# A four-layer graph network: POOL's row gathers branch-free where an item is full, with a drain behind each, and work moved between engines

### What is the reference?

```python
x = _layernorm(x + _L0_gnn_ref(...))   # 8 heads, gates and biases from edge features
x = _layernorm(x + _L1_gnn_ref(...))   # GAT, 4 heads
x = _layernorm(x + _L2_gnn_ref(...))   # GATv2, 4 heads, batch norm
x = _layernorm(x + _L3_gnn_ref(...))   # mean of 4 heads, then a second softmax over
                                       # 1/|grad_x| of row and of column
# of every layer:
ex = jnp.exp(logits - m[dst])
out = segment_sum(ex / s[dst] * h[src], dst)
```

### Which lines change?

Row gathers: one `If` for a full item, in which eight gathers follow each other without a branch, else the gathers one by one; POOL drains behind each gather. The loads of the tile numbers on DVE (`two_tiles`, a value load into registers) move from the head of a batch to a place behind a long weighing operation of the batch before. In L3a the reciprocal of the sums is made only where it is used. In the scale pass the one-hot moves from POOL (two operations of 128x784) to ScalarE (16 `Abs` of 128x49 with a bias, one `Relu` of 128x784). In `project` the statistics run two groups ahead instead of one, the column of ones and, for layer 2, the products of the self edges go to POOL. Some semaphores are shared between stages.

```diff
-                            for j in range(i * SLOTS, (i + 1) * SLOTS):
-                                with pool.If(used > j - i * SLOTS):
-                                    pool.indirect_dma_start(out=got[:, q, j, :], out_offset=None, in_=tab,
-                                                            in_offset=bass.IndirectOffsetOnAxis(ap=rec[:, q, j:j + 1], axis=0)).then_inc(got_in[q], 16)
+                            def slot(j):
+                                pool.indirect_dma_start(out=got[:, q, j, :], out_offset=None, in_=tab,
+                                                        in_offset=bass.IndirectOffsetOnAxis(ap=rec[:, q, j:j + 1], axis=0)).then_inc(got_in[q], 16)
+                                pool.drain()
+
+                            with pool.If(used > SLOTS - 1):
+                                for j in range(i * SLOTS, (i + 1) * SLOTS):
+                                    slot(j)
+                            with pool.Else():
+                                for j in range(i * SLOTS, (i + 1) * SLOTS - 1):
+                                    with pool.If(used > j - i * SLOTS):
+                                        slot(j)
...
+                def load_tiles(b, q):
+                    dve.wait_ge(rec_in[q], (b + nb * n_pass) * 32 + 32)
+                    held(c, dve)
+                    tiles[q] = two_tiles(c, dve, meta[0:1, q, 7:8])
...
-                def weigh(b, q, i):
+                def weigh(b, q, i, following=None):
...
+                        if following:
+                            load_tiles(*following)
...
-                        v.tensor_scalar(rS[:], at(c.S, q, i, H), 1e-16, float(H), ALU.add, ALU.mult)
...
-                    if grand:
-                        v.reciprocal(rS[:], rS[:])
...
                 def mean_of_heads(q, i):
+                    v.tensor_scalar(rS[:], at(c.S, q, i, H), 1e-16, float(H), ALU.add, ALU.mult)
+                    dve.drain()
+                    v.reciprocal(rS[:], rS[:])
+                    dve.drain()
...
-                def hot(b, q):
-                    pool.wait_ge(high_in, b * QS + (q + 1))
-                    pool.wait_ge(picked_done, b * QS + (q + 1))
-                    to = hot_high[:, q % 2, :, :]
-                    nc.gpsimd.tensor_tensor(to, high[:, q % 2, :].unsqueeze(2).to_broadcast([P, BJ, T]),
-                                            tile_no[:].unsqueeze(1).to_broadcast([P, BJ, T]), ALU.subtract)
-                    pool.drain()
-                    nc.gpsimd.tensor_scalar(to, to, 0.0, None, ALU.is_equal).then_inc(high_done, 1)
...
+                        for j in range(BJ):
+                            away = nc.scalar.activation(hot_high[:, q % 2, j, :], tile_no[:], ACT.Abs, bias=minus_high[:, q % 2, j:j + 1])
+                        away.then_inc(off_done, 1)
+                        act.wait_ge(off_done, b * QS + (q + 1))
+                        nc.scalar.activation(hot_high[:, q % 2, :, :], hot_high[:, q % 2, :, :], ACT.Relu, bias=c.ones[:, 0:1], scale=-1.0).then_inc(high_done, 1)
...
-                root(0)
-                norm(0)
+                for g in range(2):
+                    root(g)
+                    norm(g)
```

More of the change, by code:

```diff
@@ L129, in build @@
         c.project_sems = tuple(Signal(sem("p_" + n)) for n in ("summed", "rooted", "scaled", "normed", "turned", "copied", "mm", "st",
-                                                               "kept", "rows", "folded", "x"))
+                                                               "kept", "rows", "folded", "x", "scored"))
         c.table_sems = [Signal(sem(f"p_out{i}")) for i in range(2)]
@@ L818, in first_tables @@
         x_in = [c.sem(f"ft_x{g}") for g in range(NG)]
-        blank, turned, copied, mm_done, rows_done, keys_done = (
-            c.sem("ft_" + n) for n in ("blank", "turned", "copied", "mm", "rows", "keys"))
-        tab_out = [c.sem(f"ft_out{i}") for i in range(2)]
+        blank = c.sem("ft_blank")
+        (_, _, _, _, turned, copied, mm_done, _, keys_done, rows_done, _, _, _) = c.project_sems
+        tab_out = c.table_sems
         units = [(0, t) for t in range(T)] + [(1, t) for t in range(T)]
@@ L833, in _ @@
                 for g in range(NG):
-                    sp.wait_ge(rows_done, (g + 1) * (GT + 1))
+                    sp.wait_ge(rows_done.sem, (g + 1) * (GT + 1))
                     sp.dma_start(c.tab[0][g * GT * P:(g + 1) * GT * P, :].rearrange("(t p) r -> p t r", p=P),
-                                 st[:, g % 2, :, :]).then_inc(tab_out[g % 2], 16)
+                                 st[:, g % 2, :, :]).then_inc(tab_out[g % 2].sem, 16)
                 for i in range(2):
-                    sp.wait_ge(tab_out[i], 16 * ((NG + 1 - i) // 2))
+                    sp.wait_ge(tab_out[i].sem, 16 * ((NG + 1 - i) // 2))
             @block.tensor
@@ L846, in turn @@
                     if u >= 2:
-                        pe.wait_ge(copied, u - 1)
-                    nc.tensor.transpose(pX[u % 2][:, 0:F], (xn if natural else c.X)[:, t, :], c.ident[:]).then_inc(turned, 1)
+                        pe.wait_ge(copied.sem, u - 1)
+                    nc.tensor.transpose(pX[u % 2][:, 0:F], (xn if natural else c.X)[:, t, :], c.ident[:]).then_inc(turned.sem, 1)
                 turn(0)
@@ L853, in _ @@
                         turn(u + 1)
-                    pe.wait_ge(copied, u + 1)
+                    pe.wait_ge(copied.sem, u + 1)
                     if u >= BANKS:
@@ L857, in _ @@
                         if old_kind == 0:
-                            pe.wait_ge(rows_done, old_t + 2 + old_t // GT)
+                            pe.wait_ge(rows_done.sem, old_t + 2 + old_t // GT)
                         else:
-                            pe.wait_ge(keys_done, old_t + 1)
+                            pe.wait_ge(keys_done.sem, old_t + 1)
                     col, width = (Q0, 2 * F) if kind == 0 else (K0, F)
                     nc.tensor.matmul(pW[u % BANKS][:, 0:width], xT[:, u % 3, :], c.wt[:, col:col + width],
-                                     start=True, stop=True).then_inc(mm_done, 1)
+                                     start=True, stop=True).then_inc(mm_done.sem, 1)
             @block.scalar
@@ L867, in _ @@
                 for u in range(len(units)):
-                    act.wait_ge(turned, u + 1)
+                    act.wait_ge(turned.sem, u + 1)
                     if u >= 3:
-                        act.wait_ge(mm_done, u - 2)
-                    nc.scalar.copy(xT[:, u % 3, :], pX[u % 2][:, 0:F]).then_inc(copied, 1)
+                        act.wait_ge(mm_done.sem, u - 2)
+                    nc.scalar.copy(xT[:, u % 3, :], pX[u % 2][:, 0:F]).then_inc(copied.sem, 1)
             @block.vector
@@ L879, in _ @@
                     if kind == 0 and t % GT == 0 and g >= 2:
-                        dve.wait_ge(tab_out[g % 2], 16 * (g // 2))
+                        dve.wait_ge(tab_out[g % 2].sem, 16 * (g // 2))
                     if kind == 0 and t % GT == 0:
-                        v.tensor_copy(st[:].bitcast(I32)[:, g % 2, :, 2 * F], c.pos[:, g * GT:(g + 1) * GT]).then_inc(rows_done, 1)
-                    dve.wait_ge(mm_done, u + 1)
+                        v.tensor_copy(st[:].bitcast(I32)[:, g % 2, :, 2 * F], c.pos[:, g * GT:(g + 1) * GT]).then_inc(rows_done.sem, 1)
+                    dve.wait_ge(mm_done.sem, u + 1)
                     if kind == 0:
-                        v.tensor_copy(st[:, g % 2, t % GT, 0:2 * F], pW[u % BANKS][:, 0:2 * F]).then_inc(rows_done, 1)
+                        v.tensor_copy(st[:, g % 2, t % GT, 0:2 * F], pW[u % BANKS][:, 0:2 * F]).then_inc(rows_done.sem, 1)
                     else:
-                        v.tensor_copy(c.K[:, t, 0:F], pW[u % BANKS][:, 0:F]).then_inc(keys_done, 1)
+                        v.tensor_copy(c.K[:, t, 0:F], pW[u % BANKS][:, 0:F]).then_inc(keys_done.sem, 1)
+    for s in (turned, copied, mm_done):
+        s.base += 2 * T
+    keys_done.base += T
+    rows_done.base += T + NG
+    for i in range(2):
+        tab_out[i].base += 16 * ((NG + 1 - i) // 2)
 def project(c, layer):
@@ L909, in project @@
         recip = sb("recip", [P, GT * 4])
+        z = sb("z", [P, 2, GT, F]) if layer == 2 else None
+        dots = sb("dots", [P, GT * 4])
         pX = [ps(f"pX{i}", [P, 512]) for i in range(2)] if products else None
         pW = [ps(f"pW{i}", [P, 512]) for i in range(BANKS)] if products else None
-        (summed, rooted, scaled, normed, turned, copied, mm_done, st_done, kept, rows_done, folded, x_out) = c.project_sems
+        (summed, rooted, scaled, normed, turned, copied, mm_done, st_done, kept, rows_done, folded, x_out, scored) = c.project_sems
         tab_out = c.table_sems
@@ L972, in _ @@
                         pool.wait_ge(st_done.sem, st_done.base + (g + 1) * GT)
+                        if layer == 2:
+                            pool.wait_ge(kept.sem, kept.base + (g + 1) * GT)
```

(106 more changed lines are left out.)

8 lines of the change are left out of this document (3 added, 5 removed).

### What did one profiled run look like?

How to read it: one execution, slowest core, us unless ns; L and a number is a source line. 1 busy time by engine, 2 the same in 40 slices (tenths; PEclk the granted TensorE clock), 3 DMA queues, 4 the chain that set the end, 5 groups by cost and what they waited for, 6 DMA issues and landing times. The chain is left out here.

```text
span 6667.4 us, 81945 instructions
## 1 busy us (share of the span) xinstructions
PE 3242.6 (49%) x16977; PEld 2562.7 (38%) x16977; DVE 4025.8 (60%) x10164; ACT 1270.8 (19%) x3680; POOL 4041.9 (61%) x4078
## 2 busy tenths in 40 slices
PE   5595323333234334333423433344777777756663
PEld 5595223333233333333323333342333333346663
DVE  6312456666563334433657887775777777777776
ACT  2221100000003000000211111113555545520001
POOL 4555377777772777777177777724765566423334
PEclk7655666666666666766666666666988988878886
DMA  5341333333331222222022222213444444324442
GB/s 173 98 133 42 103 101 100 99 99 100 100 92 33 55 56 55 56 55 56 27 55 55 55 55 54 55 28 90 138 125 121 111 128 126 110 101 154 156 156 78
DMA packets 445496, 597.32 MB, mean 90 GB/s; under 512 B 155663, under 2 KB 344804, under 8 KB 437120
## 3 DMA queue, kind: packets, MB, share of 16 engines
q0 software_dynamic: 153200, 332.92, 19.2%
q1 hardware_dynamic: 259670, 252.95, 12.5%
q10 hardware_dynamic: 32452, 9.70, 0.6%
HBM read 495.85 MB, written 99.82 MB: 89 GB/s over the span
## 5 line engine op out<-in xcount | busy, mean ns | idle before, releaser
L1449 POOL DMA_INDIRECT L_got<-tab,L_rec x2541 | 2399.8, 944 | 787.5 <-issue 787.2
L1518 PE MATMUL L_acc<-L_wrow,ident 128*128 128x132 f32 (+1 forms) x6144 | 1159.6, 373 | 2268.8 <-DVE L_wrow L1649 2268.8
L1518 PEld LDWEIGHTS L_acc<-L_wrow,ident 128*128 128x128 f32 x6144 | 1127.3, 281 | 2307.4 <-issue 2307.4
L1518 PE MATMUL L3a_acc<-L3a_wrow,ident 128*128 128x512 f32 x2048 | 978.5, 639 | 342.2 <-DVE L3a_wrow L1638 239.5
L1449 POOL DMA_INDIRECT L3a_got<-tab,L3a_rec x847 | 805.8, 951 | 433.1 <-issue 433.1
L1518 PEld LDWEIGHTS L3a_acc<-L3a_wrow,ident 128*128 128x128 f32 x2048 | 414.8, 206 | 905.3 <-issue 759.2
L1494 ACT ACTIVATE L3a_wrow<-L3a_got,L3a_exa 128x128 f32<-128x128 f32 x2048 | 612.1, 387 | 319.0 <-DVE L3a_A L1669 318.8
L1476 ACT ACTIVATE L_ex<-L_lg 128x72 f32<-128x72 f32 (+1 forms) x192 | 48.8, 254 | 2496.5 <-DVE L_lg L1613 2496.5
L1884 PE MATMUL sc_acc<-sc_wrow,ident 128*128 128x130 f32 x2048 | 339.1, 342 | 219.5 <-DVE sc_wrow L1983 219.5
L1884 PEld LDWEIGHTS sc_acc<-sc_wrow,ident 128*128 128x128 f32 x2048 | 326.8, 254 | 226.8 <-DVE sc_wrow L1983 226.8
L1822 POOL TENSOR_TENSOR sc_hot_high<-sc_high,sc_tile_no 128x784 f32<-128x784 f32 x64 | 124.8, 1950 | 408.3 <-DVE sc_high L1954 408.3
(11 more groups left out here) (324 smaller groups left out, 5496.4 us busy)
## 6 DMA issues: line engine op xcount, KB each, us to landing
rows_d<-L3a_got SPq DMA_DIRECT2D x64, 1024.0 KB, 5.8
sc_rows<-rows_d SPq DMA_DIRECT2D x64, 1024.0 KB, 6.8
feat<-in_edge_attr SPq DMA_DIRECT2D x83, 640.0 KB, 4.1
L_got<-tab,L_rec POOLq DMA_INDIRECT x2541, 2.8
sc_low<-low_d SPq DMA_DIRECT2D x64, 512.0 KB
L3a_got<-tab,L3a_rec POOLq DMA_INDIRECT x847
edge_gate<-res ACTq DMA_DIRECT2D x83, 80.0 KB
tab<-pr_st SPq DMA_DIRECT2D x14, 462.0 KB, 3.4
```

Source lines behind the costliest of these rows:

```text
L1449: pool.indirect_dma_start(out=got[:, q, j, :], out_offset=None, in_=tab, in_offset=bass.IndirectOffsetOnAxis(ap=rec[:, q, j:j + 1], axis=0 ...
L1518: mm = nc.tensor.matmul(acc[u % BATCH][:, 0:W], c.ident[:], wrow[:, u % BATCH, j, :], start=(j == 0), stop=(j == SLOTS - 1))
```

### How long did it take before?

| | |
|---|---|
| median of 3 runs | 6677.28 us (6662.96 to 6685.23) |
| profiled execution, its own time | 6669.25 us |
| its span | 6667.4 us |
| POOL busy | 4041.9 us (61%) |
| DVE busy | 4025.8 us (60%) |
| PE busy | 3242.6 us (49%) |
| ACT busy | 1270.8 us (19%) |
| pass L0, 769 to 2009 us | POOL busy 922.13 of 1240 |
| pass L1, part of 2168 to 3228 us | POOL busy 770.13 of 1060 |
| pass L2, 3370 to 4432 us | POOL busy 773.81 of 1062 |
| pass L3a, 4578 to 5874 us | POOL 805.84, DVE 914.08, PE 971.56 of 1296 |
| scale pass, 5912 to 6575 us | DVE busy 517.11 of 663 |

### What happened to the run time?

Slower: a run takes 113.1% more time than it did.

The changed kernel takes 14222.4 us (median of 10 runs, 14214.36 to 14234.53) against 6669.37 us before: the ratio is 2.1313, with a 95% interval of 2.1292 to 2.1334. The range of 7000 to 9700 us did not hold it.

What follows compares the result with a forecast made beforehand. The prediction took POOL's issue of gathers to bound L0 to L2, and with drains L3a too; 6677 + 1400 + 230 + 150 - 100 = 8360 us with each term low, likeliest 8500 us, range 7000 to 9700.

Steps and rivals of the forecast that it cites:

- That gathers bound L0 to L2, and that branches between them cost nothing there: L0 to L2: POOL's issue of 2541 gathers makes 3187 us; taking the branches out gains almost nothing.
- That the drain ends the working ahead: POOL, row gathers: each next gather is prepared only after the last ended, 1400 to 2670 us more on 2541 gathers.
- the standstill's price: POOL, ahead of each drained gather: a gap of 0.85 to 1.36 us, 0.55 to 1.05 more than before.
- What the drain waits for: POOL, behind each row gather: the sequencer stands until the gather, 0.944 us long, has ended.
- L3a was given 230 to 650 us: L3a: 847 gathers at 1.8 to 2.3 us make POOL its bound, 230 to 650 us more.
- The load of the number of slots per item: POOL, once per item: now uncovered, 0.3 to 0.8 us for 512 items, 150 to 400 us.
- The gains: Scale pass and projections: small savings, entered in the sum as 100 us less.
- The tile numbers behind a long operation: Scale pass: loads moved behind long operations save about 1.3 us in three of four batches, some 60 us of 101.9.
- The projections: Projections: looking two groups ahead may give 40 us.

### Why was the prediction wrong?

The main cause of the measured time: on POOL a drain behind an indirect DMA waits until the rows have landed, so that no two gathers overlap any more. A row gather of L1 lands 2.5 us from its start, the next starts 0.83 us later, and the period becomes 3.3 us in place of 1.25 us, for 3388 gathers one after the other. Without the drains and with all else kept the changed kernel took 6532 us instead of 14222 us; the kernel before with nothing but the drain took 14566 us.

**That gathers bound L0 to L2, and that branches between them cost nothing there: right.** Branch-free and without drains, the idle time ahead of 2541 gathers was 784.5 us against 787.5 us with branches. That POOL's sequencer had worked ahead behind the running gather fits this, and so does what drains bring to light: with a drain behind each gather, a branch ahead of each one made the gap 0.07 us longer.

**That the drain ends the working ahead: right, and this was the smaller part.** The prediction took for the standstill's price 0.85 to 1.36 us of idle time ahead of each gather. The part that it meant, from release to start, is 0.83 us: with a memset of 1.82 us between gather and drain, just that much was left behind the memset. The 1.36 us that stood between a copy, a drain and a gather in the preparation is more than this; what the rest of it is was not tried.

**What the drain waits for: wrong, and this was the step that failed.** The prediction let the drain wait until POOL had "ended" the gather, and took the 0.94 us of the record for that end. But the record is the issue, and the data come later. The trace of before already told the distance: a row gather takes 2.8 us from issue to landing. Section 6 of its page has it in this line, whose 2.8 us stand for L0 (for L1, L2 and L3a that trace gives no landing):

```profile
L_got<-tab,L_rec POOLq DMA_INDIRECT x2541, 2.8
```

A wait for landing would have given, from rows known then, 2.8 - 0.94 + 0.80 = 2.66 us of gap; 2.35 us more than 0.31, on 3388 gathers, is 7960 us, and the sum about 14600 us. Instead the 2541 gathers were given 1400 to 2670 us and cost 5386 us, and L3a was given 230 to 650 us and lengthened by about 1900 us. That it is the landing is shown three ways. The gap is longer where the rows are longer (2.58 us for L0's 1028 B, landing in 2.8 us; 2.45 us for L3a's 768 B, landing in 2.6 us; 2.33 us for L1's 528 B, landing in 2.5 us). It stretched to 4.13 us when a second gather of 512 KB, which lands in 4.2 us, was put ahead of the drain in L1. And it shrank to 0.83 us when POOL had something else to do until the rows had landed.

The Trainium skill (Perfetto Trace Analysis, section "DMA Instruction — SWDGE (GPSIMD)") says that the recorded end of such an instruction is the last descriptor's making, "not when the DMA engines finish moving the data"; the trace agrees, with 0.94 us for the record of a gather of 67 KB and of one of 512 KB alike. The Trainium skill (DMA: Bandwidth & Descriptors, section "Anatomy of one DMA — SWDGE (gpsimd) path") fits a DMA issued by GpSimd with 2.0 us plus its bytes over 436 GB/s, an estimate of 2.2 us for 67 KB and 3.2 us for 512 KB; here 2.5 and 4.2 us were measured, the latter with a small gather still in flight, and the measurement decides.

**The load of the number of slots per item, forecast to cost 150 to 400 us once nothing hides it: a border cost is there, and somewhat larger.** The gap at the border of an item is about 0.95 us longer (3.2 to 3.4 us against 2.3 us), some 490 us over 512 items. How much of it is the load and how much the branch and the wait that stand there too was not tried. One drain per item, which pays one landing, one start from standstill and this border, cost 7976 - 6532 = 1444 us over no drain.

**The gains: about the right sum for partly wrong reasons.** Without the drains the rest of the change brings 137 us, where 100 us were forecast for it beside the drain. The profiled spans put it almost all in the scale pass. From its first to its last batch this took 654 us before and 538 us then, where 60 us had been forecast. The tile numbers behind a long operation took 50 us of DVE's waits away (101.9 to 52.0 us). The rest goes with the one-hot's move off POOL, which the prediction had missed. The two subtractions of 128x32 elements on DVE, which started beside POOL's large operation, took 1.61 us per batch, and 0.29 us with the one-hot on ScalarE; summed over the pass their busy time fell by 83 us, from 101.8 to 18.3 us. The two terms are together more than the 116 us gained, so not all of either shows in the time. One batch before (first fence) and in the changed kernel without drains (second):

```profile
6116.06 1.61 DVE L1957 TENSOR_TENSOR sc_lg<-sc_raw,M 128x32 f32<-128x32 f32 x2
```

```profile
6102.31 0.29 DVE L1985 TENSOR_TENSOR sc_lg<-sc_raw,M 128x32 f32<-128x32 f32 x2
```

That the two engines get in each other's way there fits these numbers, but was not tried by itself. L3a's gathers ran 29 us shorter. The projections, forecast at a gain of 40 us, gave none in sum: L3a's first gather started 15 us later than before. From L1's last gather to L2's first 176 us passed instead of 152 us, since layer 2's self-edge products take POOL 6.9 us for each group of tiles where the same steps took DVE 2.2 us, and a group there took 22 us instead of 18 us; the like stretches ahead of L1 and of L3a became 4 and 6 us shorter. DVE's direct wait for that work, in the kernel without drains:

```profile
DVE pr_dots L1120 <- POOL pr_z L989: 47.7, 7, 6.9
```

### What carries over to other kernels?

Price a drain by what its engine has in flight. For POOL behind gathers that it issued, the case tried here, that is the time from issue to landing and not the record's duration: read the landing column beside the busy one. A chain of small gathers lives on overlap; here a drain behind each turned 1.25 us a gather into 3.3 us, and one behind each item of up to eight still made the kernel 22% longer than without drains (7976 us against 6532 us). If an engine must wait for its own gathers, let it do so once behind many of them, or put other work of the engine between.

### What did the runs show of the hardware that was not expected?

- POOL's drain waits for the landing of indirect DMAs that POOL issued. Behind eight of them it costs no more than behind one (3.2 to 3.4 us at an item's border either way).
- From the end of that wait to the start of the next gather are 0.83 us (seen behind a memset that outlasts the landing); when gathers follow each other freely the whole gap is 0.30 us.
- The time on POOL for a gather of 128 rows is 0.94 us for rows of 528 B and of 4096 B; landing takes 2.5 us and 4.2 us.
- With a branch for each gather and a drain behind it a gap is 2.50 us on average over L0 to L2, with one branch for a full item 2.43 us; without drains both are 0.31 us.
